# High/low stacks of queries and keys: fourteen of them by DMA inside SBUF instead of TensorE and ScalarE

## The chip, the cores and the metric

One Trainium2 chip, all 8 cores, each with its own four of the 32 sequences. The metric is the device time in microseconds of the slowest core. A program on all cores is measured several times; the profile comes from one more execution, on its slowest core.

## The reference

One pre-norm layer on x of 32 x 256 x 128 (float32). Attention with 16 heads of 8 elements and relative positions:

```python
qkv = layernorm(x) @ W_qkv + b_qkv
q = q / sqrt(8)
score = q·k + q·pe_k[clip(j - i, -64, 64)]
attn = softmax(score)
ctx = attn·v + attn·pe_v[clip(j - i, -64, 64)]
x = x + ctx @ W_out + b_out
```

Then, on layernorm(x), a layer of 8 experts of width 256 of which each token takes its top 2, `silu(x w0) * (x w1) @ wo`, weighted by a softmax over the two gate logits, added to x.

## The kernel before, in words

**Units and slots.** A core has 4 sequences (batches b = 0 to 3). A batch is two units of 8 heads, a unit is 8 slots; a slot holds 32 query rows for 8 heads in two groups of four (g2 = 0, 1). So there are 64 attention slots, 16 a batch. Every engine has its own program, written out by hand as one loop over the slots (`for slot in range(SLOTS)`), with half slots `hs = 2*slot` and `2*slot + 1` for the small steps. Which small step comes at which half slot stands in tables: `PRE` gives it relative to the first slot of the batch (hs = 32 b), `FIRST` sets single ones. Experts begin at slot 28 (`FFN_SLOT`), a half of an expert in each slot, and fill the rest of the kernel beside attention up to slot 63; after that experts run alone.

**One slot.** TensorE makes the scores (L513, two matmuls of K = 128, then L522, sixteen small ones for the relative keys); VectorE takes the maximum (L961); ScalarE the exp (L808, twice); TensorE transposes the probabilities one slot later (L534), ScalarE evacuates them (L816); at slot + 5 TensorE transposes the relative band (`band_transposes`, L547); every fourth slot it does the context (L571 to L577). GpSimd masks far positions (L375).

**The band by way of HBM.** SyncE stores the probabilities of each slot (`store_p`, L299) once their exp is done, and after every second slot, at an even one, waits until the store of the odd slot before has landed and issues four loads (`load_prel`, L309) that read the band back on a skewed pattern. The loads that SyncE issues at slot s hold slots s-2 and s-1; TensorE takes them at slots s+3 and s+4. All of SyncE's DMAs stand in one program order; a wait in it holds everything behind it.

**High and low stacks.** Queries and keys are split into a rounded float32r part (`qk_hi`, ScalarE, L742) and the rest (`qk_lo`, VectorE, L897). The score matmuls contract over 128 rows that hold, for each of four heads, four parts of 8 rows: queries as high, high, low, low and keys as high, low, high, low. `stack` (L460 to L470) makes such a group of four heads on TensorE: two matmuls for queries and two for keys with K = 32, with selection matrices `sel`, into the PSUM bank LX. `take_stack` (L744 to L748) evacuates it on ScalarE into `qk[:, b % 2, g, :, :]`. There are four groups a batch (g = 0, 1 for the first unit, 2, 3 for the second), so 16; the first two go another way at the start (PT, RT). The other fourteen are at these slots of TensorE: batch 0: 0, 2; batch 1: 11, 12, 15, 16; batch 2: 25, 28, 31, 32; batch 3: 41, 44, 47, 48. Many small steps share the bank LX, and TensorE waits (`lx_free`) until the last has been evacuated. GpSimd then multiplies the query part of a group by a mask of its four heads (`build_a2`, L353 to L363, `head4`), four products for each group, at a slot just after; scores of a unit wait for both of its groups and all its products.

Of the kernel before, what the change touches and what calls it, by code (L numbers as in the profile page):

```python
# [15 lines left out]
F32 = mybir.dt.float32  # L16
# [7 lines left out]
P = 128  # L24
# [23 lines left out]
PRE = {"SUMS": -38, "NORM": -34, "ROWS_T": -30, "PROJECT": -26, "HI": -24, "LO": -22, "STACK0": -14, "VALUES": -13,  # L48
       "STACK1": -8, "SPREAD0": -6, "SPREAD1": -4, "STACK2": -2, "STACK3": 0, "SPREAD2": 8, "SPREAD3": 10}
FIRST = {("SUMS", 1): 1, ("NORM", 1): 6, ("ROWS_T", 1): 14, ("PROJECT", 1): 16, ("HI", 1): 18, ("LO", 1): 20,  # L50
         ("VALUES", 1): 19, ("STACK0", 1): 22, ("VALUES", 0): 2, ("STACK2", 0): 0, ("STACK3", 0): 4}
POST = {"CX0": -6, "CX1": 2, "CN_T": 4, "OUT_PROJ": 6, "NORM_2": 9, "XS": 10, "GATE": 12, "GE": 14, "GATE_SUM": 15, "WEIGHTS": 16}
FAR_T, FAR_P = 6, 12
# [35 lines left out]
def layer_program(nc, x, w_qkv, small, sel_in, ek_win, pick_in, w0, w1, wo, out):  # L89
    ctx = ExitStack()  # L90
    with ctx:
# [21 lines left out]
        head4 = sb("head4", [P, GH])  # L113
# [98 lines left out]
        s_oct, s_masks, s_selr, s_sel8 = sem("s_oct"), sem("s_masks"), sem("s_selr"), sem("s_sel8")  # L212
# [7 lines left out]
        s_stk = [sem(f"s_stk{g}") for g in range(4)]  # L220
# [32 lines left out]
        STACK = {before(f"STACK{g}", b): (b, g) for b in range(NB) for g in range(4) if b > 0 or g > 1}  # L253
# [7 lines left out]
        BUILD_A2 = {(before(f"STACK{g}", b) // 2 + 1, g % 2): (UB * b + g // 2, g % 2)  # L261
# [6 lines left out]
        @block.sync  # L268
        def _(sp):
            sp.dma_start(resid[:, 0, :, :], x_v[0]).then_inc(s_x[0], 16)  # L270
            sp.dma_start(small_sb[:, 0:FIRST_COLS], small[:, 0:FIRST_COLS]).then_inc(s_id, 16)
            sp.dma_start(ek_w, ek_win).then_inc(s_ekw, 16)
            sp.dma_start(wqkv_sb[:, :], w_qkv).then_inc(s_wqkv, 16)
            sp.dma_start(sel_f, sel_in.rearrange("p g m -> p (g m)")).then_inc(s_sel, 16)
            sp.dma_start(small_sb[:, FIRST_COLS:SMALL_COLS], small[:, FIRST_COLS:SMALL_COLS]).then_inc(s_small, 16)
            sp.dma_start(resid[:, 1, :, :], x_v[1]).then_inc(s_x[1], 16)


            sp.wait_ge(s_zero, 1)
# [12 lines left out]

            def store_p(s):
                u, n = divmod(s, UH)
                sp.wait_ge(s_exp, NG * (s + 1))
                if u >= 1:
                    sp.wait_ge(s_pr[n // 2], u * 64)
                k0, k1, i0 = near(n)
                sp.dma_start(scr_cols(n, i0, k1 - k0), prob[:, u % 2, n, :, k0:k1]).then_inc(s_pw[n // 2], 16)  # L299

            def load_prel(v, n):

                sp.wait_ge(s_pw[n // 2], v * 32 + 32)
                if v == 0:
                    sp.wait_ge(s_pmargin, 16 * 4)
                else:
                    sp.wait_ge(s_rt_ps, (v - 1) * UH + n + 2)
                for h in range(GH):
                    sp.dma_start(prel[QS * h:QS * h + QS, n:n + 2, :, :].rearrange("p n x i -> p (n x) i"),  # L309
                                 scr_band(n, h)).then_inc(s_pr[n // 2], 16)  # L310

            for slot in range(SLOTS + 1):
                if slot < UH * NU:
                    store_p(slot)
                t = slot - 1
                if 0 <= t < UH * NU and t % 2 == 1:
                    load_prel(t // UH, t % UH - 1)
                for b in range(NB):
                    if slot == ACC_SLOT[NE * b + NE - 1] + 1:
                        sp.wait_ge(s_acc, NC * NE * (b + 1))  # L320
                        sp.dma_start(out_v[b], resid[:, b, :, :]).then_inc(s_out, 16)
            sp.wait_ge(s_out, 16 * NB)

        @block.gpsimd
        def _(gp_):
# [27 lines left out]
            def build_a2(u, g2):  # L353
                b, half = divmod(u, UB)
                g = 2 * half + g2
                gp_.wait_ge(s_stk[g], b + 1)
                if u >= 2:
                    gp_.wait_ge(s_s, UH * (u - 1))
                for k in range(4):
# [3 lines left out]
                                      head4[:, :].unsqueeze(1).to_broadcast([P, R, GH]), ALU.mult).then_inc(s_a2, 1)  # L363
# [69 lines left out]
        def _(pe):  # L433
# [60 lines left out]
            def scores(slot):  # L494
# [133 lines left out]
            stack(0, 0, PT)  # L628
            stack(0, 1, RT)
# [3 lines left out]
            def st_pre(hs):  # L633
# [94 lines left out]
        def _(act):  # L728
# [25 lines left out]
            f(qk[:, 0, 0, 1, :], PT[:, S:2 * S], ACT.Copy).then_inc(s_stk[0], 1)  # L754
# [3 lines left out]
            def st_pre(hs):  # L758
# [4 lines left out]
                if hs in STACK:  # L763
                    take_stack(*STACK[hs])
# [93 lines left out]
        def _(dve):  # L858
# [96 lines left out]
            V.tensor_copy(qk[:, 0, 1, 1, :], RT[:, S:2 * S]).then_inc(s_stk[1], 1)  # L955
# [240 lines left out]
```

## Time and profile before

| what | us |
|---|---|
| median of 3 runs | 272.17 (272.17 to 272.42) |
| the profiled execution | 272.51 |
| its span, first to last instruction, slowest core (core 2) | 270.7 |
| spans of the eight cores | 268.0 to 270.7 |
| TensorE busy | 247.8 |
| VectorE busy | 176.2 |
| ScalarE busy | 142.3 |
| GpSimd busy | 89.0 |

TensorE's busy time counts a stretch in which at least one matmul is under way; a single matmul's duration overlaps its neighbours'. In the views, PE is TensorE, PEld its weight loads, DVE VectorE, ACT ScalarE, POOL GpSimd, SPq SyncE's queue. "L309" is line 309 of the kernel. Issuing a DMA is not counted as busy time of an engine. Where a line has x4, four instructions of the same line are merged, and the time is from the first start to the last end. "[0.91 <-DMA ...]" is the idle time of the engine ahead of the instruction and what ended it.

### The profile page before, as it was taken

How to read it: one execution, taken by the hardware profiler on the slowest of the kernel's cores; microseconds unless marked ns; L12 is line 12 of the kernel's file. 1: busy time of each engine (PE TensorE's matmuls, PEld its weight loads, DVE VectorE, ACT ScalarE, POOL GpSimd, SP SyncE). 2: the span in 40 equal slices, each digit the busy share in tenths (PEclk: the TensorE clock that was granted, in tenths of full speed). 3: DMA queues.
4: the chain of work that ended last, by engine and by line, in shares of the span. 5: the costliest groups of instructions: out<-in, count | busy, mean ns of one | idle time of the engine just before them, and what ended most of it. 6: DMA issues, size and time to landing. Idle time of an engine off the chain costs nothing.

```text
span 270.7 us, 8901 instructions; the slowest of 8 cores (268.0 to 270.7 us)
## 1 busy us (share of the span) xinstructions
PE 247.8 (92%) x3470; PEld 209.1 (77%) x3470; DVE 176.2 (65%) x422; ACT 142.3 (53%) x321; POOL 89.0 (33%) x159
## 2 busy tenths in 40 slices
PE   6759979998898898999999999999999999888993
PEld 2337657786677687888998898888988889877993
DVE  4977754575576679447674686365657555379883
ACT  1135654746456475756575757575757572322220
POOL 4506999698022344702123154311111210010000
PEclk9765888999999999999999999999999999999999
DMA  6993543543455454434353444444444442000000
GB/s 120 268 281 107 114 102 74 116 118 71 101 107 118 87 105 80 75 71 91 63 91 59 88 91 96 75 90 90 73 76 88 92 92 41 2 0 4 19 2 19
DMA packets 42473, 23.40 MB, mean 86 GB/s; under 512 B 8512, under 2 KB 41664, under 8 KB 42432
## 3 DMA queue, kind: packets, MB, share of 16 engines
q1 hardware_dynamic: 42432, 22.84, 39.8%
q8 instruction: 28, 0.46, 0.8%
q14 instruction: 13, 0.11, 0.3%
HBM read 13.19 MB, written 9.63 MB: 84 GB/s over the span
## 4 chain that ended last, share of the span: by engine, by line
PE 68%; DMA 11%; DVE 10%; SPq 4%; issue 4%; ACT 2%; DVEq 0%; ACTq 0%
PE o_b L612 11%; PE pt_b L534 7%; PE s_b L522 6%; DMA pscr<-prob 6%; PE h_b L598 5%; PE rt_b L571 5%; PE s_b L513 4%; DMA prel<-pscr 4%; PE h_b L600 4%; PE h_b L599 4%; PE rt_b L547 4%; SPq L309 4%; PE rt_b L574 2%; DVE nmax L961 2%; PE lx_b L465 2%
## 5 line engine op out<-in xcount | busy, mean ns | idle before, releaser
L961 DVE TENSOR_REDUCE nmax<-s_b 128x2 f32<-128x512 f32 x50 | 34.5, 689 | 41.7 <-PE s_b L522 41.6
L808 ACT ACTIVATE prob<-s_b,nmax 128x256 f32<-128x256 f32 x100 | 42.0, 471 | 35.5 <-DVE nmax L961 35.5
L375 POOL TENSOR_TENSOR pm<-pT,tri 128x256 f32<-128x256 f32 x32 | 23.4, 732 | 91.6 <-ACT pT L816 89.7
L816 ACT ACTIVATE pT<-pt_b 128x512 f32<-128x512 f32 x64 | 38.3, 599 | 12.6 <-PE pt_b L534 11.2
L534 PE MATMUL pt_b<-small_sb,prob 128*128 128x128 f32 x256 | 39.8, 280 | 0.0
L612 PE MATMUL o_b<-wo_sb,ffn 128*128 128x128 f32 x256 | 34.2, 276 | 3.5 <-DVE resid L1053 3.4
L361 POOL TENSOR_TENSOR a<-qk,head 128x256 fp32r<-128x256 f32 x56 | 32.6, 614 | 10.1 <-ACT qk L748 10.1
L612 PEld LDWEIGHTS o_b<-wo_sb,ffn 128*128 128x128 f32 x256 | 31.2, 191 | 4.5 <-DVE ffn L1042 3.7
L598 PE MATMUL h_b<-xw_hi,w_hi 128*128 128x256 f32 x100 | 31.8, 318 | 0.0
L534 PEld LDWEIGHTS pt_b<-small_sb,prob 128*128 128x128 f32 x256 | 31.1, 146 | 0.4 <-issue 0.2
L547 PE MATMUL rt_b<-small_sb,prel 128*128 128x128 f32 x128 | 25.2, 279 | 4.2 <-DMA prel<-pscr 3.5
L824 ACT ACTIVATE rT<-rt_b 128x256 f32<-128x256 f32 x41 | 15.7, 384 | 25.2 <-PE rt_b L547 25.2
L513 PE MATMUL s_b<-qk,a 128*128 128x256 f32 x100 | 24.8, 330 | 3.8 <-DVE qk L955 3.4
L600 PE MATMUL h_b<-xw_hi,w_lo 128*128 128x256 f32 x100 | 28.2, 282 | 0.0
L599 PE MATMUL h_b<-xw_lo,w_hi 128*128 128x256 f32 x100 | 28.0, 280 | 0.0
L522 PE MATMUL s_b<-ek,a 64*32 64x72 f32 (+15 forms) x800 | 23.3, 291 | 0.0
L571 PE MATMUL rt_b<-pT,val 128*32 128x128 f32 x512 | 20.4, 275 | 1.8 <-issue 1.0
L839 ACT ACTIVATE ffn<-h_b 128x512 f32<-128x512 f32 x25 | 15.0, 601 | 11.2 <-PE h_b L600 11.2
L547 PEld LDWEIGHTS rt_b<-small_sb,prel 128*128 128x128 f32 x128 | 15.4, 142 | 6.7 <-issue 5.6
L598 PEld LDWEIGHTS h_b<-xw_hi,w_hi 128*128 128x128 f32 x100 | 18.8, 188 | 2.2 <-issue 0.7
L1036 DVE SCALAR_TENSOR_TENSOR ffn<-ffn,h_b 128x512 f32<-128x512 f32 x25 | 17.0, 681 | 5.2 <-ACT ffn L839 5.2
L1053 DVE SCALAR_TENSOR_TENSOR resid<-o_b,wf,resid 128x128 f32<-128x128 f32 x64 | 19.3, 343 | 1.3 <-PE o_b L612 1.3
(157 smaller groups left out, 489.6 us busy)
## 6 DMA issues: line engine op xcount, KB each, us to landing
prel<-pscr SPq DMA_DIRECT2D x128, 64.0 KB, 2.9
pscr<-prob SPq DMA_DIRECT2D x32, 160.0 KB, 3.0
pscr<-prob SPq DMA_DIRECT2D x16, 128.0 KB, 3.1
pscr<-prob SPq DMA_DIRECT2D x16, 96.0 KB, 3.1
prob<-w SPq DMA_DIRECT2D x1, 1024.0 KB, 11.1
ffn<-w SPq DMA_DIRECT2D x1, 1024.0 KB, 13.5
resid<-x SPq DMA_DIRECT2D x4, 128.0 KB, 5.9
out<-resid SPq DMA_DIRECT2D x4, 128.0 KB, 2.5
```

Source lines behind the costliest of these rows:

```text
L513: mm(o[:, g2, 0:S], a2[:, u % 2, g2, QS * n:QS * n + QS, :].rearrange("p q h -> p (q h)"), qk[:, b % 2, 2 * half + g2, 1, :], start=True, ...
L522: last = mm(o[32 * i:32 * i + 32, g2, k0:k0 + width], a1[rows, u % 2, oct_, :, :].rearrange("p q h -> p (q h)"), ek[rows, c, j0:j0 + width ...
L534: last = tr(PT[:, S * g2 + P * kc:S * g2 + P * kc + P], prob[:, v % 2, n, g2, P * kc:P * kc + P], ident)
L547: last = tr(RT[:, P * g2:P * g2 + P], prel[:, n, g2, :], ident)
L571: mm(o_of(g2, m), val[:, b % 2, kc, UH * half + GH * g2 + m, :], pT[:, k, :, g2, kc, m, :], start=(kc == 0), stop=False)
L598: mm(o_m, w01_hi[:, i, e, cols], xw_hi[:, b % 2, :], start=True, stop=False)
L599: mm(o_m, w01_hi[:, i, e, cols], xw_lo[:, b % 2, :], start=False, stop=False)
L600: last = mm(o_m, w01_lo[:, i, e, cols], xw_hi[:, b % 2, :], start=False, stop=True)
L612: last = mm(OB[:, D * c:D * c + D], act_of[j % RING][:, S * m + P * c:S * m + P * c + P], wo_sb[:, e, m, :], start=(m == 0), stop=(m == NM ...
L808: f(prob[:, u % 2, n, g2, :], logits(slot)[:, g2, 0:S], ACT.Exp, bias=nmax[:, slot % 2, g2:g2 + 1], scale=1.0).then_inc(s_exp, 1)
L816: f(pT[:, hu % 2, hp, :, :, :, :].rearrange("p x c h q -> p (x c) h q"), PT[:, :].rearrange("p (a q h) -> p a h q", a=NG * NC, h=GH), ACT. ...
L961: V.tensor_reduce(nmax[:, slot % 2, :], logits(slot)[:, :, 0:S], AX.X, ALU.max, negate=True).then_inc(s_mx, 1)
```

## The change

The fourteen groups after the first two are no longer made by TensorE and ScalarE. SyncE writes each with six DMAs from `qk_hi` and `qk_lo` straight into `qk`, 32 partitions each, rows of 2 KB (the first and the last) or 1 KB. The rows of a group are then ordered by part (32 rows of each part) and no longer by head, so GpSimd's products take another mask, `head_part`, which VectorE makes once with a reduction ahead of the first `shifted_keys`. In SyncE's loop a group comes after the store and, at an even slot, after the four loads. The slots of SyncE: batch 0: 0, 1; batch 1: 11, 12, 13, 14; batch 2: 23, 24, 26, 27; batch 3: 39, 40, 42, 43. GpSimd's products stay at their slots for batches 2 and 3 (26, 29, 32, 33 and 42, 45, 48, 49), move from 1, 3 to 3, 4 in batch 0 and from 12, 13, 16, 17 to 13, 14, 16, 17 in batch 1. The first two groups stay as they are, with a semaphore of their own. The waits that protect `qk_hi` and `qk_lo` from being overwritten now look at the DMAs' landings.

```diff
-PRE = {"SUMS": -38, "NORM": -34, "ROWS_T": -30, "PROJECT": -26, "HI": -24, "LO": -22, "STACK0": -14, "VALUES": -13,
-       "STACK1": -8, "SPREAD0": -6, "SPREAD1": -4, "STACK2": -2, "STACK3": 0, "SPREAD2": 8, "SPREAD3": 10}
+PRE = {"SUMS": -38, "NORM": -34, "ROWS_T": -30, "PROJECT": -26, "HI": -24, "LO": -22, "STACK0": -18, "VALUES": -13,
+       "STACK1": -16, "SPREAD0": -6, "SPREAD1": -4, "STACK2": -12, "STACK3": -10, "SPREAD2": 8, "SPREAD3": 10}
-         ("VALUES", 1): 19, ("STACK0", 1): 22, ("VALUES", 0): 2, ("STACK2", 0): 0, ("STACK3", 0): 4}
+         ("VALUES", 1): 19, ("STACK0", 1): 22, ("STACK1", 1): 24, ("STACK2", 1): 26, ("STACK3", 1): 28, ("VALUES", 0): 2, ("STACK2", 0): 0, ("STACK3", 0): 2}
+A2_AT = {0: (None, None, 3, 4), 1: (-3, -2, 0, 1), 2: (-6, -3, 0, 1), 3: (-6, -3, 0, 1)}
...
+        def stacked(b, g):
+            return 96 * (b + 1) if g > 1 else 96 * b
...
-        STACK = {before(f"STACK{g}", b): (b, g) for b in range(NB) for g in range(4) if b > 0 or g > 1}
+        STACK = {before(f"STACK{g}", b) // 2: (b, g) for b in range(NB) for g in range(4) if b > 0 or g > 1}
...
-        BUILD_A2 = {(before(f"STACK{g}", b) // 2 + 1, g % 2): (UB * b + g // 2, g % 2)
+        BUILD_A2 = {(UB * UH * b + A2_AT[b][g], g % 2): (UB * b + g // 2, g % 2)
...
+            def stack(b, g):
+                sp.wait_ge(s_hi, b + 1)
+                sp.wait_ge(s_lo, b + 1)
+                if b >= 2:
+                    sp.wait_ge(s_s, UB * UH * (b - 1))
+                rows, k = slice(32 * g, 32 * g + 32), b % 2
+                sp.dma_start(qk[0:32, k, g, :, :].bitcast(F32), qk_hi[rows, k, :, :].bitcast(F32)).then_inc(s_stk[g], 16)
+                sp.dma_start(qk[32:64, k, g, 0, :].bitcast(F32), qk_hi[rows, k, 0, :].bitcast(F32)).then_inc(s_stk[g], 16)
+                sp.dma_start(qk[32:64, k, g, 1, :].bitcast(F32), qk_lo[rows, k, 1, :].bitcast(F32)).then_inc(s_stk[g], 16)
+                sp.dma_start(qk[64:96, k, g, 0, :].bitcast(F32), qk_lo[rows, k, 0, :].bitcast(F32)).then_inc(s_stk[g], 16)
+                sp.dma_start(qk[64:96, k, g, 1, :].bitcast(F32), qk_hi[rows, k, 1, :].bitcast(F32)).then_inc(s_stk[g], 16)
+                sp.dma_start(qk[96:128, k, g, :, :].bitcast(F32), qk_lo[rows, k, :, :].bitcast(F32)).then_inc(s_stk[g], 16)
...
                     load_prel(t // UH, t % UH - 1)
+                if slot in STACK:
+                    stack(*STACK[slot])
...
             def build_a2(u, g2):
-                gp_.wait_ge(s_stk[g], b + 1)
+                gp_.wait_ge(s_stk[g], stacked(b, g))
+                gp_.wait_ge(s_head, 1)
...
-                                      head4[:, :].unsqueeze(1).to_broadcast([P, R, GH]), ALU.mult).then_inc(s_a2, 1)
+                                      head_part[:, :].unsqueeze(1).to_broadcast([P, R, GH]), ALU.mult).then_inc(s_a2, 1)
...
             def scores(slot):
                 if n == 0:
-                    pe.wait_ge(s_stk[2 * half], b + 1)
-                    pe.wait_ge(s_stk[2 * half + 1], b + 1)
+                    if u == 0:
+                        pe.wait_ge(s_stk_boot, 2)
+                    else:
+                        pe.wait_ge(s_stk[2 * half], stacked(b, 2 * half))
+                        pe.wait_ge(s_stk[2 * half + 1], stacked(b, 2 * half + 1))
...
-                if hs in STACK:
-                    lx_free()
-                    stack(*STACK[hs])
...
             def hi_parts(b):
                 if b >= 2:
-                    act.wait_ge(s_stk_ps, (b - 1) * 4)
+                    act.wait_ge(s_stk_ps, 2)
+                    for g in range(4):
+                        if stacked(b - 2, g):
+                            act.wait_ge(s_stk[g], stacked(b - 2, g))
...
-            def take_stack(b, g):
-                act.wait_ge(s_stk_ps, b * 4 + g + 1)
-                if b >= 2:
-                    act.wait_ge(s_s, UB * UH * (b - 1))
-                f(qk[:, b % 2, g, :, :], LX[:, :].rearrange("p (w s) -> p w s", w=2), ACT.Copy).then_inc(s_stk[g], 1)
...
+            V.tensor_reduce(head_part[:, :], oct16.rearrange("p (s h) -> p h s", h=GH), AX.X, ALU.add).then_inc(s_head, 1)
```

## Rows read from the trace of the kernel before

**Rows 1.** The page's busy time, first line: share of the span and instructions.

```profile
PE 247.8 (92%) x3470; PEld 209.1 (77%) x3470; DVE 176.2 (65%) x422; ACT 142.3 (53%) x321; POOL 89.0 (33%) x159
```

**Rows 2.** Stretches: us, busy PE PEld DVE ACT POOL; granted clock, DMA share, GB/s.

```profile
70.00:94.00 24.00, 21.10 (x372) 16.53 (x356) 15.75 (x34) 13.28 (x31) 6.18 (x10) 1.00 0.50 104
...
107.00:135.00 28.00, 27.96 (x420) 24.73 (x427) 16.94 (x35) 17.77 (x42) 7.93 (x13) 1.00 0.40 77
```

**Rows 3.** The chain that ended last, in order of time: start, us, what.

```profile
29.87 2.98 DMA pscr<-prob
...
51.95 3.56 DMA pscr<-prob
...
55.53 0.32 SPq L309
...
57.37 2.92 DMA pscr<-prob
...
61.62 5.11 DMA prel<-pscr
```

**Rows 4.** SyncE's queue in order of time: start, us, line, operation, count.

```profile
27.29 1.86 SPq L309 DMA_DIRECT2D prel<-pscr  x4
...
67.58 1.75 SPq L309 DMA_DIRECT2D prel<-pscr  x4
...
99.71 2.54 SPq L309 DMA_DIRECT2D prel<-pscr  x4
...
120.18 1.86 SPq L309 DMA_DIRECT2D prel<-pscr  x4
```

**Rows 5.** TensorE in order of time: where it takes loaded bands (L547).

```profile
72.31 0.41 PE L547 MATMUL rt_b<-small_sb,prel 128*128 128x128 f32 x2 [0.91 <-DMA prel<-pscr]
...
108.85 0.38 PE L547 MATMUL rt_b<-small_sb,prel 128*128 128x128 f32 x2
...
131.30 0.38 PE L547 MATMUL rt_b<-small_sb,prel 128*128 128x128 f32 x2
```

**Rows 6.** Line L309, the loads: issue in ns, min/median/max, then landing.

```profile
L309 SPq DMA_DIRECT2D prel<-pscr x128: 320/431/3404, 27.3 to 225.4; - x128
...
DMA to landing us min/median/max: 1.9/2.9/5.1
```

**Rows 7.** TensorE in order of time: stacks, what follows, scores of slots 8, 16.

```profile
24.72 0.58 PE L465 MATMUL lx_b<-qk_hi,sel 32*128 32x256 f32 x1
...
25.87 0.47 PE L534 MATMUL pt_b<-small_sb,prob 128*128 128x128 f32 x1
...
38.92 0.54 PE L513 MATMUL s_b<-qk,a 128*128 128x256 f32 x2
...
60.93 0.48 PE L513 MATMUL s_b<-qk,a 128*128 128x256 f32 x2
...
110.17 0.38 PE L465 MATMUL lx_b<-qk_hi,sel 32*128 32x256 f32 x1
...
110.83 0.39 PE L598 MATMUL h_b<-xw_hi,w_hi 128*128 128x256 f32 x1
```

**Rows 8.** Groups by line and shape: busy us, mean ns | idle before.

```profile
L748 ACT ACTIVATE qk<-lx_b 128x512 fp32r<-128x512 f32 x14 | 8.4, 597 | 1.4 <-PE lx_b L466 1.4
...
L936 DVE TENSOR_REDUCE head<-small_sb 128x4 f32<-128x128 f32 x1 | 0.3, 277 | 0.0
```

**Rows 9.** GpSimd in order of time: mask products of unit 1 and unit 2.

```profile
32.77 2.33 POOL L361 TENSOR_TENSOR a<-qk,head 128x256 fp32r<-128x256 f32 x4
...
56.97 2.32 POOL L361 TENSOR_TENSOR a<-qk,head 128x256 fp32r<-128x256 f32 x4
```

**Rows 10.** Score matmuls (L513) of core 6 by stretch, with the granted clock.

```profile
core 6: us, PE busy (x) PEld busy (x), PEclk, DMA share, GB/s
...
58.70:71.80 13.10, 2.21 (x8) 1.43 (x9) 0.74 0.37 81
71.80:82.50 10.70, 1.93 (x9) 1.23 (x9) 1.00 0.52 109
```

More of the change, by code:

```diff
@@ L112, in layer_program @@
         oct16, oct8 = sb("oct16", [P, 16]), sb("oct8", [P, 8])
-        head4 = sb("head4", [P, GH])
+        head4, head_part = sb("head4", [P, GH]), sb("head_part", [P, GH])
         w01_hi = sb("w01_hi", [P, 2, NE, HID], F32R)
@@ L211, in layer_program @@
         s_zero, s_pmargin, s_mh, s_ekt = sem("s_zero"), sem("s_pmargin"), sem("s_mh"), sem("s_ekt")
-        s_oct, s_masks, s_selr, s_sel8 = sem("s_oct"), sem("s_masks"), sem("s_selr"), sem("s_sel8")
+        s_head, s_oct, s_masks, s_selr, s_sel8 = sem("s_head"), sem("s_oct"), sem("s_masks"), sem("s_selr"), sem("s_sel8")
         s_e = [sem(f"s_e{c}") for c in range(NC)]
@@ L219, in layer_program @@
         s_hi, s_lo, s_stk_ps, s_v_ps, s_v = (sem(n) for n in ("s_hi", "s_lo", "s_stk_ps", "s_v_ps", "s_v"))
-        s_stk = [sem(f"s_stk{g}") for g in range(4)]
+        s_stk_boot, s_stk = sem("s_stk_boot"), [sem(f"s_stk{g}") for g in range(4)]
         s_sp_ps, s_a1, s_a2 = sem("s_sp_ps"), sem("s_a1"), sem("s_a2")
@@ L458, in project, with stack @@
                     lx_taken.append((s_qk32, b * 2 + 2))
-            def stack(b, g, o=LX):
-                pe.wait_ge(s_hi, b + 1)
-                pe.wait_ge(s_lo, b + 1)
+            def stack(g, o):
+                pe.wait_ge(s_hi, 1)
+                pe.wait_ge(s_lo, 1)
                 rows = slice(32 * g, 32 * g + 32)
                 for w in range(2):
-                    mm(o[:, S * w:S * w + S], sel[rows, 2 * w, :], qk_hi[rows, b % 2, w, :], start=True, stop=False)
-                    last = mm(o[:, S * w:S * w + S], sel[rows, 2 * w + 1, :], qk_lo[rows, b % 2, w, :],
+                    mm(o[:, S * w:S * w + S], sel[rows, 2 * w, :], qk_hi[rows, 0, w, :], start=True, stop=False)
+                    last = mm(o[:, S * w:S * w + S], sel[rows, 2 * w + 1, :], qk_lo[rows, 0, w, :],
                               start=False, stop=True)
                 last.then_inc(s_stk_ps, 1)
-                if o is LX:
-                    lx_taken.append((s_stk[g], b + 1))
             def spread(u, k, o=LX):
@@ L627, in _ @@
             pe.wait_ge(s_selr, NG + 1)
-            stack(0, 0, PT)
-            stack(0, 1, RT)
+            stack(0, PT)
+            stack(1, RT)
             spread(0, 0, OB)
@@ L753, in _ @@
             act.wait_ge(s_masks, 2)
-            f(qk[:, 0, 0, 1, :], PT[:, S:2 * S], ACT.Copy).then_inc(s_stk[0], 1)
+            f(qk[:, 0, 0, 1, :], PT[:, S:2 * S], ACT.Copy).then_inc(s_stk_boot, 1)
             for h in range(GH):
@@ L762, in st_pre @@
                     take_xnT(ROWS_T[hs])
-                if hs in STACK:
-                    take_stack(*STACK[hs])
                 if hs == FAR_T:
@@ L894, in lo_parts @@
                 if b >= 2:
-                    dve.wait_ge(s_stk_ps, (b - 1) * 4)
+                    dve.wait_ge(s_stk_ps, 2)
+                    for g in range(4):
+                        if stacked(b - 2, g):
+                            dve.wait_ge(s_stk[g], stacked(b - 2, g))
                     dve.wait_ge(s_sp_ps, (b - 1) * UB * 2)
@@ L954, in _ @@
             take_spread(0, 1, HP[:, 0, :])
-            V.tensor_copy(qk[:, 0, 1, 1, :], RT[:, S:2 * S]).then_inc(s_stk[1], 1)
+            V.tensor_copy(qk[:, 0, 1, 1, :], RT[:, S:2 * S]).then_inc(s_stk_boot, 1)
             def max_of(slot):
```

## The prediction

> **What bounds the kernel now.** I read four views, in this order. First the page's busy shares and the table by stretch. TensorE is busy 92% of the span [rows 1], but evenly it is not: 27.96 of 28 us between 107 and 135 us, 21.10 of 24 between 70 and 94 [rows 2]. The first stretch lies in the stage from slot 28 on, where expert work fills every slot; the second is attention alone. Two stages, two limits, and each edit has to be priced in its own.
>
> Second, for the attention stage, the chain of waits. It runs through SyncE's queue: a store of an odd slot (3.56 us to its landing), load issues of 0.32 us and more, the next odd store (2.92), a load (5.11) [rows 3]. SyncE's own program goes round: odd store, wait for it to land, four loads, next odd store at once. The queue in order of time shows the same: a group of loads starts at 67.58 and takes 1.75, the store behind it goes out at 57.37, 0.10 us after the loads of 55.53 end [rows 3, 4]. TensorE feels it where it takes the loaded bands: at 72.31 it has sat idle 0.91 us for a landing [rows 5]. Of the twelve load groups up to slot 24 I count eight with under 0.7 us between landing and use.
>
> Third, the same two views later. The loads issued from 99.71 (for slots 26 and 27) have their last issue 0.43 before their end at 102.25, so at 101.8; with the median landing of 2.9 us [rows 6] they are there at 104.7, and TensorE takes them at 108.85 [rows 5]: 4.1 us of slack. For slots 32 and 33 the same sum, from 120.18 [rows 4] to 131.30 [rows 5], gives 6.8. There SyncE has room and TensorE has none.
>
> **The change, part by part.**
>
> *Fourteen stacks leave TensorE.* A stack is four matmuls. At full clock it holds TensorE from 110.17 to 110.83, 0.66 us; at the half clock of the start from 24.72 to 25.87, 1.15 us [rows 7]. Seven lie at slot 28 or later, where TensorE is the bound; seven in the stage that SyncE paces, where after slot 2 they cover only waiting.
>
> *Fourteen evacuations leave ScalarE*, 8.4 us in all [rows 8]. It is busy 17.77 of 28 us in the expert stage [rows 2], so I cost them at nothing; TensorE is the cover, and what they delayed in its order is small beside 0.66 a stack.
>
> *One reduction joins VectorE before the first scores*, like the one of 277 ns [rows 8], on the chain that leads to them: +0.3 (0 to 0.3).
>
> *Eighty-four DMAs join SyncE's queue*, six a group. The unknown is the issue time from SBUF to SBUF at 32 rows each. The nearest rows are the loads: 431 ns at the median [rows 6], four of them and their gaps 1.75 us [rows 4]. They have 128 rows. I take 0.45 with the gap, 2.7 us a group. No row has 32-row transfers, so the lower end is nothing (removing no work, they can't gain); the upper is 6 x 0.48 and one long issue, the worst of which took 3404 ns [rows 6]. The Trainium skill (DMA: Bandwidth & Descriptors, "Issuing engines are not separate DMA queues") says that the time to initiate a DMA is usually small relative to the DMA itself. By that rule a group would cost SyncE next to nothing and the sum would be that of the first rival. The trace has 1.75 us of issues beside a 2.9 us landing, which is not small, and I go by it.
>
> *Where they fall in SyncE's order.* The group of an odd slot comes between the odd store and its landing: a wait of about 3.1 us covers 2.7, but the even store (0.4) must go out too, so about 0.4 sticks out where the landing is short (0 to 0.8). The group of an even slot comes after the four loads and ahead of the next odd store, with nothing above it: all 2.7 us join the loop.
>
> - Slots 0 and 1 (batch 0). TensorE loses two stacks of 1.15 us, but SyncE issues twelve DMAs from about 21.2 to 27.0. The first loads, at 27.29 [rows 4], would go at 27.5 and end at 29.4; the store at 29.87 [rows 3], which waited for an exp, then follows at once. Gain 0.4 (from +0.5 to -2.3, the whole of both stacks).
> - Slots 11 to 14 (batch 1). Even slots 12 and 14 add 5.4, slot 13 adds 0.4, slot 11 nothing (its landing is the 3.56). The loads for slots 14 and 15, those of 67.58, move by 5.8, and TensorE already waits for them at 72.31. From there to slot 24 the loop is SyncE's, so nothing is regained: +5.8 (0 to +8).
> - A new wait in GpSimd. The second mask product of unit 2 waits for the group of slot 12: issued 57.3 to 60.0, landed at 62.5, four products in 2.32 us [rows 9], ready at 64.8, where TensorE starts on slot 16 at 60.93 [rows 7]. That is +3.9 at slot 16; it runs beside the 5.8, which comes three slots on and covers it. Behind it on GpSimd stand masks that are used only at slot 21. For unit 1 the products move behind one mask and two weight splits, 3.0 us, from 35.1 [rows 9] to 38.1, and are used by slot 8 at 38.92 [rows 7]: nothing, at worst 1 us.
> - Slots 23 to 27 (batch 2). Two even and two odd groups, 5.4 + 0.8 = 6.2, against 4.0 us of slack: +2.2 (0 to +4.5).
> - Slots 39 to 43 (batch 3). SyncE gets late by 3 us at most, against 5 to 6 of slack: nothing.
> - From slot 32 on five stacks leave a bound TensorE: 5 x 0.66 = -3.3 (the two of slots 28 and 31 are eaten by the wait before).
>
> Sum: 0.3 - 0.4 + 5.8 + 2.2 - 3.3 = +4.6 us. The profiled execution took 272.51 (span 270.7 and 1.8 around it), so 277.1 by its own time; it lies 0.34 above the median of 272.17, and against the median the forecast is **276.8 us**.
>
> **The rivals.**
>
> *Faster: issues are cheap (0.30).* At 0.12 us an issue a group costs 0.7: slots 12 and 14 add 1.4, batch 2 stays inside its slack, the start gains 1.4 less the reduction's 0.3, and all seven late stacks count, -4.6. Sum -4.3, 267.9 us. It decides below about 1.7 us a group, 0.28 an issue, where the line through the two sums crosses zero. For it: a quarter of the rows of a load. Against: stores and loads of different sizes all take about 0.4 to issue.
>
> *The queue holds back (0.12).* Twelve of SyncE's 192 stores and loads take over 1 us to issue. In the tight slots 48 new issues would bring three more, each some 1.2 us longer, in the loop itself: 276.8 + 3.6 = 280.4.
>
> *The clock falls (0.07).* A TensorE that waits longer may lose its clock. On core 6 eight score matmuls (four slots) take 13.1 us at a granted clock of 0.74, against 10.7 at 1.00 [rows 10]: +2.4, 279.2. The Trainium skill (TensorE: Matmul & The Clock Gate, "What's actually happening") has the slow state as the default, which activity lifts. Against: core 2, whose waits I went through, keeps 1.00 from 70 us on [rows 2].
>
> *No gain among the experts (0.08).* Scores, maximum, exp, next scores is a chain through VectorE and ScalarE; if it binds once the stacks are gone, the 3.3 do not come: 280.1. Against it stand the 27.96 of 28 us.
>
> **How the numbers follow.** The forecast case has 0.43, its own range 274 to 279.5 by the bounds above. The range must reach into the fast rival at one end and the queue at the other: 268.3 to 281.5. A measurement here tells 0.2%, about 0.5 us, from no change. Faster by more: the first rival's 0.30 and 0.02 of the forecast's tail. Within it: 0.07, the ground between the two. Slower: 0.61.
>
> **What would show it.** Right: SyncE's groups of six last 2.5 to 2.9 us; the odd stores behind slots 12 and 14 go out that much later; TensorE idles for bands or for the product of slot 16, some 5 us in all between 60 and 80 us, and again near slot 31; the stretch from 107 on stays full, and each late slot that had a stack is 0.66 shorter. Wrong: groups under 1.7 us, an odd store that is not late, or TensorE at slot 24 no later than now.

## The result and the profile after

The changed kernel takes **303.41 us** (median of 4 runs, 302.93 to 305.02) against 272.3 (4 runs, 272.17 to 272.91): ratio 1.1148, 95% interval 1.1102 to 1.1194. It is slower, as forecast, but by 31 us and not by 4.6. The forecast's range ended at 281.5. The direction was right, the size was not, and neither were two steps of the working behind it (the issue time, and what covers the odd groups).

The page of the changed kernel (its profiled execution took 303.67, its span on the slowest core, now core 6, 301.6): the line that answers to [rows 1], then the chain that ended last, by engine and by line.

```profile
PE 246.5 (82%) x3414; PEld 208.6 (69%) x3414; DVE 173.6 (58%) x423; ACT 136.4 (45%) x307; POOL 89.1 (30%) x159
...
PE 42%; SPq 28%; DMA 12%; DVE 8%; issue 6%; ACT 2%; POOL 0%; DVEq 0%; ACTq 0%; POOLq 0%
```

Every engine has less to do or the same, and the span is 31 us longer. The chain says who took it: SyncE's queue has 28% of the chain, some 84 us. On the page of before it has 4%, and TensorE 68%.

SyncE's queue in order of time over slots 12 to 15 of batch 1, the stretch that answers to 67.58 in [rows 4]. L324 to L329 are the six DMAs of a group, L304 the stores, L314 the loads.

```profile
63.12 1.88 SPq L314 DMA_DIRECT2D prel<-pscr  x4
65.10 0.51 SPq L324 DMA_DIRECT2D qk<-qk_hi  x1
65.65 0.59 SPq L325 DMA_DIRECT2D qk<-qk_hi  x1
...
68.18 0.59 SPq L329 DMA_DIRECT2D qk<-qk_lo  x1
68.87 0.53 SPq L304 DMA_DIRECT2D pscr<-prob  x1
69.50 0.51 SPq L324 DMA_DIRECT2D qk<-qk_hi  x1
...
73.29 0.53 SPq L304 DMA_DIRECT2D pscr<-prob  x1
73.92 3.29 SPq L314 DMA_DIRECT2D prel<-pscr  x4
77.30 0.51 SPq L324 DMA_DIRECT2D qk<-qk_hi  x1
...
81.08 2.75 SPq L304 DMA_DIRECT2D pscr<-prob  x2
84.95 1.75 SPq L314 DMA_DIRECT2D prel<-pscr  x4
...
128.90 3.04 SPq L314 DMA_DIRECT2D prel<-pscr  x4
...
190.10 3.09 SPq L314 DMA_DIRECT2D prel<-pscr  x4
```

The last two rows are loads of batches 2 and 3 and are used further down. Read the others as a clock with no pauses. From 63.12 to 81.6 SyncE never waits: each DMA of a group takes 0.59 us (the first 0.51) and the next starts 0.04 later, so a group fills 65.10 to 68.77, about 3.7 us. A store takes 0.38 us to issue elsewhere and 0.53 right behind a group. The chain of waits runs through exactly these rows, issue after issue, from 63.12 to the landing of the loads of 84.95:

```profile
68.18 0.59 SPq L329
68.78 0.05 issue
68.87 0.53 SPq L304
```

TensorE's side, in order of time: the scores of slot 16 (L536), a band (L570, which was L547) in the same batch, one after batch 2's groups and one after batch 3's. The first two answer to 60.93 in [rows 7] and 72.31 in [rows 5].

```profile
72.89 0.77 PE L536 MATMUL s_b<-qk,a 128*128 128x256 f32 x2 [4.15 <-POOL a L383]
...
88.52 0.66 PE L570 MATMUL rt_b<-small_sb,prel 128*128 128x128 f32 x2 [4.87 <-DMA prel<-pscr]
...
134.50 0.66 PE L570 MATMUL rt_b<-small_sb,prel 128*128 128x128 f32 x2 [7.05 <-DMA prel<-pscr]
...
195.79 0.41 PE L570 MATMUL rt_b<-small_sb,prel 128*128 128x128 f32 x2 [4.30 <-DMA prel<-pscr]
```

The view of waits sums up the bands: 31.5 us of TensorE's idle time, eight times, ended by a load's landing. Setting the start of each slot's scores (core 6) against the same slot of before (core 2) gives where the delay arises: 4.5 us by slot 6, 13.8 more from slot 12 to 22, 8.4 more from 22 to 34, then 0.8 back by slot 47, and 4.7 lost by slot 50. From there to the end nothing changes.

The stretches of core 6 say the same: us, busy time and count by engine, granted clock, DMA share, GB/s. Set them beside [rows 2].

```profile
66.00:106.00 40.00, 28.39 (x448) 22.58 (x451) 17.16 (x38) 15.06 (x33) 13.95 (x24) 0.79 0.40 95
...
157.00:190.00 33.00, 32.79 (x496) 28.90 (x495) 23.65 (x61) 20.44 (x49) 9.29 (x16) 1.00 0.37 87
```

In 66 to 106 TensorE works 71% of the time, at a mean granted clock of 0.79 of the 2.4 GHz level; in 157 to 190 it is full again, at 1.00.

### The profile page after: what moved, and what is told of

The parts are those of the page before. It is cut to its first block, busy times and chain, and to the rows that moved or that the text cites. A ratio compares the mean times of both kernels' runs of the same rounds, so it can differ in the third digit from the quotient of the medians.

```text
span 301.6 us, 8859 instructions; the slowest of 8 cores (288.7 to 301.6 us)
## 1 busy us (share of the span) xinstructions
PE 246.5 (82%) x3414; PEld 208.6 (69%) x3414; DVE 173.6 (58%) x423; ACT 136.4 (45%) x307; POOL 89.1 (30%) x159
## 4 chain that ended last, share of the span: by engine, by line
PE 42%; SPq 28%; DMA 12%; DVE 8%; issue 6%; ACT 2%; POOL 0%; DVEq 0%; ACTq 0%; POOLq 0%
SPq L314 10%; PE o_b L635 7%; DMA pscr<-prob 6%; DMA prel<-pscr 5%; PE pt_b L557 5%; PE s_b L545 4%; PE rt_b L594 3%; PE h_b L621 3%; PE rt_b L570 3%; SPq L326 3%; PE s_b L536 3%; SPq L327 3%; PE h_b L623 3%; PE h_b L622 3%; SPq L304 2%
## 5 line engine op out<-in xcount | busy, mean ns | idle before, releaser
L570 PE MATMUL rt_b<-small_sb,prel 128*128 128x128 f32 x128 | 27.0, 296 | 32.9 <-DMA prel<-pscr 31.5
L831 ACT ACTIVATE pT<-pt_b 128x512 f32<-128x512 f32 x64 | 38.3, 598 | 30.5 <-PE pt_b L557 29.1
L557 PE MATMUL pt_b<-small_sb,prob 128*128 128x128 f32 x256 | 43.1, 296 | 0.8 <-ACT pT L831 0.8
L570 PEld LDWEIGHTS rt_b<-small_sb,prel 128*128 128x128 f32 x128 | 16.2, 151 | 36.1 <-issue 28.5
L383 POOL TENSOR_TENSOR a<-qk,head_part 128x256 fp32r<-128x256 f32 x56 | 32.6, 613 | 22.2 <-DMA qk<-qk_lo 22.2
L557 PEld LDWEIGHTS pt_b<-small_sb,prob 128*128 128x128 f32 x256 | 33.8, 155 | 1.9 <-ACT prob L823 1.3
L536 PE MATMUL s_b<-qk,a 128*128 128x256 f32 x100 | 26.2, 346 | 8.1 <-POOL a L383 4.2
L545 PE MATMUL s_b<-ek,a 64*32 64x72 f32 (+15 forms) x800 | 24.3, 301 | 0.0
L536 PEld LDWEIGHTS s_b<-qk,a 128*128 128x128 f32 x100 | 16.6, 208 | 10.2 <-issue 4.5
```

What stands on the lines that cost most here:

```text
L383: gp_.tensor_tensor(a2[:, u % 2, g2, cols, :], qk[:, b % 2, g, 0, cols].bitcast(F32).unsqueeze(2).to_broadcast([P, R, GH]), head_part[:, : ...
L536: mm(o[:, g2, 0:S], a2[:, u % 2, g2, QS * n:QS * n + QS, :].rearrange("p q h -> p (q h)"), qk[:, b % 2, 2 * half + g2, 1, :], start=True, ...
L545: last = mm(o[32 * i:32 * i + 32, g2, k0:k0 + width], a1[rows, u % 2, oct_, :, :].rearrange("p q h -> p (q h)"), ek[rows, c, j0:j0 + width ...
L557: last = tr(PT[:, S * g2 + P * kc:S * g2 + P * kc + P], prob[:, v % 2, n, g2, P * kc:P * kc + P], ident)
L570: last = tr(RT[:, P * g2:P * g2 + P], prel[:, n, g2, :], ident)
L831: f(pT[:, hu % 2, hp, :, :, :, :].rearrange("p x c h q -> p (x c) h q"), PT[:, :].rearrange("p (a q h) -> p a h q", a=NG * NC, h=GH), ACT. ...
```

## The experiments

Ratios are against the kernel before on the same chip. The chip of m1, e1, e3 and e5 had a median of before of 274.9 us, those of the others 270.9 to 271.4; absolute times of different chips are not compared.

**1. What one issue costs (m1).** The kernel before, and behind its end nine bursts of six DMAs on SyncE, each burst waiting for its landing:

```diff
+            for i, (k, g) in enumerate(places):
+                sp.dma_start(qk[32:64, k, g, 0, :].bitcast(F32), qk_hi[0:32, k, 0, :].bitcast(F32)).then_inc(s_bench[0], 16)
+            sp.wait_ge(s_bench[0], 96)
...
```

> The kernel before, and behind its last output nine bursts of six DMAs each on SyncE, each burst waited for before the next. Nothing in the layer itself changes, so the span grows by the bursts alone, 9 x (6 x 0.3 to 0.65 us + 2 to 3 us of landing) = 35 to 60 us. In the changed kernel a DMA of the stacks holds SyncE 0.59 us and 0.04 of gap where a load holds it 0.43. What decides that is open. Theory A, the path: SBUF to SBUF costs about 0.6 at any row size and number (bursts 1, 2, 3, 4 and 7 alike), HBM on one side 0.4. Theory B, the rows: 32 rows of 1 KB cost 0.6 on every path, 128 rows less. Theory C, the bytes a row: 64-byte rows are cheap, 2 KB rows dear.

Issue time in ns, min/median/max of each burst: inside SBUF with 32 rows of 1 KB (L330), of 2 KB (L333), 128 rows (L336), 32 rows of 64 B (L339); then HBM to SBUF (L342), SBUF to HBM (L345), both with 32 rows of 1 KB; inside SBUF again, from another tile (L348); and the kernel's own band load (L352) and a store with 128 rows (L356).

```profile
L330 SPq DMA_DIRECT2D qk<-qk_hi x6: 590/592/607, 272.8 to 276.0; - x6
...
L333 SPq DMA_DIRECT2D qk<-qk_hi x6: 507/590/592, 277.8 to 280.9; - x6
...
L336 SPq DMA_DIRECT2D qk<-qk_hi x6: 532/601/602, 282.9 to 286.1; - x6
...
L339 SPq DMA_DIRECT2D qk<-qk_hi x6: 556/592/592, 288.2 to 291.3; - x6
...
L342 SPq DMA_DIRECT2D prel<-w_qkv x6: 311/418/423, 293.0 to 295.6; - x6
...
L345 SPq DMA_DIRECT2D pscr<-qk_hi x6: 308/421/422, 298.8 to 301.0; - x6
...
L348 SPq DMA_DIRECT2D prel<-wqkv_sb x6: 517/591/592, 302.5 to 305.6; - x6
...
L352 SPq DMA_DIRECT2D prel<-pscr x6: 322/432/434, 307.5 to 309.8; - x6
...
L356 SPq DMA_DIRECT2D pscr<-qk_hi x6: 347/447/456, 313.3 to 315.6; - x6
```

Two levels of the median, and what parts them is the path: 0.59 to 0.60 us with both ends in SBUF, in five bursts, and 0.42 to 0.45 with one end in HBM, in four (core 2 of one run). Four times the rows change 0.01, and 32 times the bytes a row nothing. The forecast asked "32 rows or 128", which was the wrong question.

**2. SyncE's queue alone (e1, e17).** The kernel before, all stacks on TensorE, and 84 small DMAs inside SBUF, six behind each of the changed kernel's slots. Nobody waits for them. In e1 each group waits for the one before the last; in e17 for nothing.

```diff
+                if slot in EXTRA:          # the fourteen slots of the change
+                    extra(EXTRA.index(slot))
```

> The kernel before, all its stacks on TensorE, with six DMAs more on SyncE at each of the 14 places of the change. They copy 128 or 256 bytes a row from a constant tile into one that nobody reads, so no engine waits for them and they move almost no bytes (0.02 of those of the change). Queue theory (the 84 issues in SyncE's program order delay the stores and loads behind them): 84 x 0.63 = 53 us of SyncE, 300 to 310 us, as the changed kernel or a little more, since no stack has left TensorE. Rival, the data (3.6 MB more on the DMA engines): 272 to 275. Rival, the new waits for the stacks (mask products, scores of a unit): 272 to 275.

Two runs, 296.5 and 315.9 us, before 274.9: far above the 272 to 275 of both rivals, but too far apart for a size, so it was made again without its own waits. That one moves still fewer bytes, 32 or 64 a row.

> The kernel before with 84 small DMAs inside SBUF, six behind each of the changed kernel's slots, that nobody waits for and that wait for nothing. All stacks stay on TensorE. Queue theory: SyncE alone gives most of the delay: ratio 1.07 to 1.09 (+20 to +24). If the waits for the stacks' data carry a large part, it is below 1.06.

296.45 us, ratio 1.0927 (1.0828 to 1.1025): +25.1 us, where the changed kernel on the same chip (experiment 4) has +30.3. So about four fifths of the loss come with no stack moved, no product waiting and no byte of queries or keys copied. What makes the other 5 us is not shown. The starts of the scores (median of the eight cores, one profiled execution of each kernel) say only where they arise: batch 1 costs 9.7 us here and 13.0 in the changed kernel, batch 3 1.2 and 4.3, and batch 2 about the same in both.

Matmuls are slower here, too. TensorE runs the same 3470 as before, and its busy time is 8 us above the 247.8 of [rows 1]; how much of it is in the 25 us is not shown:

```profile
PE 255.8 (87%) x3470; PEld 216.7 (73%) x3470; DVE 175.2 (59%) x422; ACT 143.2 (48%) x321; POOL 89.3 (30%) x159
```

**3. Fewer issues, the same bytes (e6).** The change with high and low in one tile, so that one DMA writes the query and the key part of 32 rows: four a group, 64 KB each.

```diff
-                sp.dma_start(qk[0:32, k, g, :, :].bitcast(F32), qk_hi[rows, k, :, :].bitcast(F32)).then_inc(s_stk[g], 16)
...
+                for part, (q_lo, k_lo) in enumerate(((0, 0), (0, 1), (1, 0), (1, 1))):
+                    flat = qk_parts[rows, k, :, :, :].rearrange("p w e s -> p (w e) s")
+                    first, step = q_lo, 2 + k_lo - q_lo
+                    sp.dma_start(qk[32 * part:32 * part + 32, k, g, :, :].bitcast(F32),
+                                 flat[:, first:first + step + 1:step, :].bitcast(F32)).then_inc(s_stk[g], 16)
```

> The change with four DMAs a group instead of six; each moves both parts of one source (high and low lie in one tile here), same slots, same bytes. Queue theory: issue time goes by count, 4 x 0.63 = 2.5 us a group instead of 3.75, so the delay falls by more than a third, since the slack eats a larger share: 285 to 294 us, groups of 2.5 us in SyncE's queue. Rival A (bytes or rows written decide): the groups still take 3.7 us and the time stays at 300 to 306. By the forecast's own sum (2.7 us a group gave +4.6) this run would be at 277.

280.94 us, ratio 1.034 (1.0296 to 1.0383): +9.2, below the range expected. SyncE's queue at slots 12 and 13:

```profile
59.48 2.51 SPq L327 DMA_DIRECT2D qk<-qk_parts  x4
62.08 0.52 SPq L304 DMA_DIRECT2D pscr<-prob  x1
62.70 2.50 SPq L327 DMA_DIRECT2D qk<-qk_parts  x4
...
65.91 1.86 SPq L314 DMA_DIRECT2D prel<-pscr  x4
```

The count decides the issue time, not the bytes: 2.5 us a group. Fourteen groups shorter by 1.25 us are 17.5 us of SyncE's time, and 21 us of the kernel's (30.3 less 9.2). That is more than the issues themselves can give back. TensorE's busy time falls with them, from 247.1 to 241.7 us for the same 3414 matmuls (median of the eight cores, in both cases), as its granted clock is higher (0.945 to 0.969 against 0.915 to 0.937); how much of that is in the 21 is not shown. And this is nearly the forecast's own case: it took 2.7 us a group and got +4.6, where 2.5 us a group cost 9.2. So a wrong issue time is not its only fault.

**4. One stage at a time (e9, e8, e15, e3, e16).** Only the groups named are by DMA, the rest stay on TensorE and ScalarE at the slots of before:

```diff
-        STACK = {before(f"STACK{g}", b) // 2: (b, g) for b in range(NB) for g in range(4) if b > 0 or g > 1}
+        STACK = {11: [(1, 0)], 12: [(1, 1)], 13: [(1, 2)], 14: [(1, 3)]}      # e8; the others alike
```

Batch 0:

> Only the two groups of batch 0 (slots 0 and 1) are written by DMA. Queue theory: the twelve issues take 7.5 us of SyncE instead of the 5.4 of the forecast, so the first loads start near 31.9 instead of 27.3 us and slot 6 starts 4.5 us late, and nothing behind it gives that back: ratio 1.013 to 1.018 (+3.5 to +4.8). The forecast's term for it was -0.4, ratio 0.9985. Rival: the freed TensorE and the slack of slots 8 to 10 give it back: ratio 1.000 to 1.005.

Batch 1:

> Only the four groups of batch 1 (slots 11 to 14) are written by DMA; the rest stays on TensorE. If the delays of the stages add up (score starts of the changed kernel were later by 4.5 us after slots 0 and 1, 13.8 more after slots 11 to 14, 8.4 more after slots 23 to 27), this run is 11 to 14 us above the kernel before: ratio 1.04 to 1.05. The rival is that a delay is partly given back behind the stage by the slack of slots 24 to 30: ratio 1.02 to 1.03. The forecast's term was 5.8, ratio 1.021.

Batch 2:

> Only batch 2's four groups (slots 23 to 27) are written by DMA. In the changed kernel's trace the scores got 8.4 us later in this stage. If the stages add up: +7 to +10, ratio 1.027 to 1.036. With the bands' slack of 2.5 to 4 us in the kernel before still unspent it may be less. The forecast's term was +2.2 and two stacks' 1.3 of gain at most, ratio 1.005 to 1.008.

Batch 3:

> Only the four groups of batch 3 go by DMA (slots 39, 40, 42, 43 of SyncE), the other ten stay on TensorE and ScalarE. Queue theory: 24 issues are 15 us in five slots of 3 us, beside 5 us of slack; TensorE waits at slot 47 for the load of slots 42/43, the changed kernel lost 3.8 us there, 4 stacks give back 2.6: 272.5 to 275. Data rival: this stage has the idlest DMA engines, so the stacks' 2.6 us come through: 269 to 270.5. My forecast's own terms gave 269.6 here (nothing for the queue).

All but batch 3:

> The changed kernel without the groups of batch 3, which stay on TensorE. If batch 3's groups cost the same in place as alone (+3.7), this run is 3 to 5 us faster than the changed kernel, ratio 1.095 to 1.105. If the forecast's nothing were right, it would be 0.66 a stack slower than the changed kernel, ratio 1.12 or more.

And the changed kernel beside the last and batch 2's:

> The changed kernel once more, beside the others on the same chip: ratio 1.11 to 1.12.

| groups by DMA | ratio (95%) | us | forecast's term |
|---|---|---|---|
| batch 0 | 1.0154 (1.0107 to 1.0202) | +4.2 | -0.4 |
| batch 1 | 1.0516 (1.0472 to 1.0561) | +14.0 | +5.8 |
| batch 2 | 1.0319 (1.0264 to 1.0374) | +8.6 | +2.2 |
| batch 3 | 1.0133 (1.0079 to 1.0188) | +3.7 | 0 |
| all but batch 3 | 1.0955 (1.0928 to 1.0982) | +25.9 | |
| all (the change) | 1.1117 (1.1076 to 1.1159) | +30.3 | |

The us are the ratio times the median of before on that chip. In the table's last column the gain of the late stacks (-3.3) is not shared out. The four stages alone add up to 30.5, and the whole is 30.3; taking batch 3 out of the whole gives back 4.4, and alone it costs 3.7. So the loss is, within the 1 to 1.5 us by which each of these terms is uncertain, a sum of four local ones: what one stage loses the next ones do not give back. Batch 3 alone, the term that the forecast put at nothing, on core 4: SyncE at slots 42 to 44, and TensorE at the band.

```profile
158.76 0.77 SPq L312 DMA_DIRECT2D pscr<-prob  x1
159.65 0.51 SPq L332 DMA_DIRECT2D qk<-qk_hi  x1
...
164.05 2.08 SPq L322 DMA_DIRECT2D prel<-pscr  x4
```

```profile
168.39 0.41 PE L581 MATMUL rt_b<-small_sb,prel 128*128 128x128 f32 x2 [2.10 <-DMA prel<-pscr]
```

The groups of slots 42 and 43 stand one behind the other with only a store between (this is the fastest of the ten runs; the median lost more). Two neighbours spend the 5 us of slack together.

**5. Even and odd slots (e10, e11).** Of batch 1 only slots 12 and 14 by DMA, or only 11 and 13.

```diff
+        STACK = {12: [(1, 1)], 14: [(1, 3)]}      # e10
+        STACK = {11: [(1, 0)], 13: [(1, 2)]}      # e11
```

> Of batch 1 only the groups of the even slots 12 and 14 are written by DMA. The forecast took an even group to join SyncE's loop whole, so two of 3.75 us give +7.5, ratio 1.027 (1.022 to 1.031); with the delays of a longer stage one behind the other it is that sum, with free time between slots 12 and 14 less.

> Of batch 1 only the groups of the odd slots 11 and 13 are written by DMA. The forecast hid them under the odd store's landing and let 0.4 us of slot 13 stick out: ratio 1.001. With what the changed kernel's trace shows (group 3.75 us, even store behind it 0.53, landing 2.1) 2.2 us of each stick out: +2 to +4.4, ratio 1.008 to 1.016. Rival: place in the loop does not matter and the odd pair costs as much as the even pair, ratio 1.025 or more.

Even: 1.0221 (1.0174 to 1.0268), +6.0 of 7.5 us of queue, the low end of what was expected. Odd: 1.0174 (1.0139 to 1.0209), +4.7, above what was expected. The forecast's rule (an even group joins the loop whole) holds for four fifths, and its cover for the odd ones does not hold. SyncE in the odd run, core 2, around the group of slot 11:

```profile
50.44 0.38 SPq L312 DMA_DIRECT2D pscr<-prob  x1
50.91 0.62 SPq L332 DMA_DIRECT2D qk<-qk_hi  x1
...
54.11 0.59 SPq L337 DMA_DIRECT2D qk<-qk_lo  x1
54.79 0.53 SPq L312 DMA_DIRECT2D pscr<-prob  x1
55.42 2.46 SPq L322 DMA_DIRECT2D prel<-pscr  x4
```

Here the odd store takes 3.3 us to land, at 53.7; the loads that wait for it go out at 55.42, 1.7 late, and at slot 13 2.3 late: 4.0 together. In the changed kernel the store of slot 13 (68.87) lands faster:

```profile
L304 SPq DMA_DIRECT2D pscr<-prob x1: 528/528/528, 68.9 to 68.9; - x1
...
DMA to landing us min/median/max: 2.1/2.1/2.1
```

So at slot 13 the cover is 2.1 us and not 3.1, and the loads of 73.92 are 2.9 us late. There is a group right ahead of this store, but that alone does not make a landing short: the fourteen stores behind a group in this trace take 2.0 to 4.1 us to land (the one of 81.08 takes 3.9), those right behind loads 1.9 to 4.3 (core 6). Even and odd alone add up to 10.7, the four together cost 14.0. The shorter cover at slot 13 can explain 1 of these 3 us; what the rest is stays open.

**6. Another queue (e5).** All 84 DMAs issued by GpSimd, ahead of its work of the slot:

```diff
-                sp.dma_start(qk[0:32, k, g, :, :].bitcast(F32), qk_hi[rows, k, :, :].bitcast(F32)).then_inc(s_stk[g], 16)
+                gp_.dma_start(qk[0:32, k, g, :, :].bitcast(F32), qk_hi[rows, k, :, :].bitcast(F32)).then_inc(s_stk[g], 16)
```

> The changed kernel with the same 84 DMAs at the same slots, issued by GpSimd instead of SyncE. Same bytes, same destinations, same waits for them. Queue theory: SyncE's stores and loads go back to their pace of before and the 31 us shrink by more than half, to 268 to 285, depending on what an issue costs GpSimd (no row shows it; its mask products and far masks then stand behind the issues). Data rival: 295 or more, as the same bytes move at the same slots. Waits rival: about 300.

285.03 us, ratio 1.0354 (1.0314 to 1.0394): +9.7. SyncE no longer carries the copies, but GpSimd needs 0.50 us an issue, and its products for slot 16 now stand behind three groups. GpSimd in order of time, and TensorE waiting for it:

```profile
62.42 0.54 POOL L433 DMA_DIRECT2D qk<-qk_hi  x1
...
65.42 2.32 POOL L376 TENSOR_TENSOR a<-qk,head_part 128x256 fp32r<-128x256 f32 x4
...
69.38 0.59 POOL L433 DMA_DIRECT2D qk<-qk_hi  x1
...
72.43 2.32 POOL L376 TENSOR_TENSOR a<-qk,head_part 128x256 fp32r<-128x256 f32 x4
```

```profile
75.00 0.77 PE L547 MATMUL s_b<-qk,a 128*128 128x256 f32 x2 [10.49 <-POOL a L376]
```

One wait of 10.49 us is most of the loss; the same product makes TensorE wait once more, 2.8 us, for the first unit that needs one. The queue is another, the mechanism the same: issues stand ahead of something that is due.

**7. Only where there is room (e4, e7, e12).** Late groups only, spread out. On SyncE six, one in four slots; on GpSimd seven, each the last thing in its slot; then those seven with four DMAs each.

```diff
+        STACK = {30: [(2, 2)], 34: [(2, 3)], 38: [(3, 0)], 42: [(3, 1)], 46: [(3, 2)], 50: [(3, 3)]}      # e4, SyncE
+        STACK = {25: [(2, 1)], 28: [(2, 2)], 30: [(2, 3)], 38: [(3, 0)], 40: [(3, 1)], 43: [(3, 2)], 45: [(3, 3)]}      # e7, e12, GpSimd
```

> Only six groups are written by SyncE's DMAs, one at each of slots 30, 34, 38, 42, 46 and 50; the other ten stay on TensorE. Queue theory (what counts is 3.75 us of SyncE per group against the slack it meets): at slot 30 and later SyncE's loop has about 3.4 us free in each pair of slots and its loads are 4 to 5 us early, so one group in four slots is absorbed; TensorE, the bound there, gets rid of 6 x 0.66 = 4.0 us. About 4 us faster than before, ratio 0.985 (0.982 to 0.993). Rival A (any SBUF-to-SBUF stack harms, by a cost that lies in the DMA itself and not in the queue's position): slower by a seventh of the 31 us for each, ratio above 1.02. Rival B (chain of scores binds among the experts, stacks off TensorE gain nothing): ratio 1.000 within 0.3%.

> Seven late groups are issued by GpSimd, each last in its slot (25, 28, 30, 38, 40, 43, 45); the rest stays on TensorE. GpSimd issues one in 0.50 us, 3.0 us a group, and is busy a third of the span. Queue theory: SyncE is not touched, GpSimd has room at these slots, TensorE loses up to 7 x 0.66 = 4.6 us: ratio 0.984 (0.981 to 0.993), the same as or slightly better than the six groups on SyncE. Rival A (GpSimd's masks and products become late again, as they did by 12 us at slot 16): ratio above 1.01, with TensorE waiting for a mask at slots 26 to 48. Rival B (no gain among the experts): 1.000 within 0.3%.

> The seven late groups issued by GpSimd, with four DMAs a group instead of six (high and low in one tile, as in the kernel with four DMAs on SyncE). GpSimd spends 2.0 us a group instead of 3.0. If its issues still cost something there, this run is faster than with six, ratio 0.980 to 0.986; if what is left of the 4.6 us is lost elsewhere, the same as with six, 0.986 to 0.990.

Ratios: 0.9912 (0.9879 to 0.9945), 0.9879 (0.9848 to 0.991), 0.9854 (0.9827 to 0.9881). All three are faster than both kernels, by 0.9 to 1.5%, with 1 outside each interval. The last takes 266.96 us against 271.15, 4.0 us for seven stacks: 0.57 each. Its interval overlaps that of e7, so that four DMAs beat six here is not shown. On SyncE the six late groups gave 2.4 us where 4.0 were hoped for. The group of slot 30 is as long as ever, and TensorE does not wait for it (core 4):

```profile
105.69 1.87 SPq L322 DMA_DIRECT2D prel<-pscr  x4
107.67 0.61 SPq L332 DMA_DIRECT2D qk<-qk_hi  x1
...
111.48 0.59 SPq L337 DMA_DIRECT2D qk<-qk_lo  x1
112.17 1.06 SPq L312 DMA_DIRECT2D pscr<-prob  x2
```

The store of slot 31 goes out 4.4 us after its exp, and its band lands 3.7 us before TensorE takes it. In e12 TensorE is as full as in [rows 2], with seven stacks less to do in the whole kernel:

```profile
107.00:135.00 28.00, 27.82 (x427) 24.49 (x427) 16.97 (x35) 17.78 (x41) 9.66 (x17) 1.00 0.39 99
```

## Why the prediction was wrong, point by point

- **What bounds each stage: right.** SyncE's loop up to slot 24, TensorE from slot 28 on, and the slack of 4 to 6 us between them. The gains of experiment 7 all lie beyond that loop. But the losses do not all lie in it: batch 3's arises where TensorE was the bound, once the groups had spent SyncE's slack.
- **Issue time, "I take 0.45 with the gap, 2.7 us a group": the step that failed first.** It is 0.59 and 0.04, 3.7 us. Its source, the rows of the loads, does not bear on it, because their path is another (experiment 1). The upper bound, too, was taken from them (6 x 0.48), so the range was built on the same mistake. The Trainium skill (DMA: Bandwidth & Descriptors, "Issuing engines are not separate DMA queues") has the time to initiate a DMA as usually small relative to the DMA. The forecast went against it on the row of the loads, and the trace does more so: six issues take 3.7 us and each lands in about 2 us.
- **Odd groups hidden, 0.4 sticking out at slot 13 and nothing at 11: failed.** They stick out by 3.4 (slot 11: landed at 59.7 by its 2.9 us, loads at 63.12, one issue of the group took 1.70) and 2.9 (slot 13). A group of 3.7 and a store of 0.5 do not fit under a wait of 3.1, and the wait itself is not a fixed 3.1: at slot 13 it was 2.1.
- **Batch 1, +5.8: measured +14.0.** The rows of core 6 give it term by term: two even groups 3.8 + 3.8, two odd ones 3.4 + 2.9, together 13.9. That this meets 14.0 to 0.1 is partly luck, as one issue of 1.70 is in it, and neither the long loads of 73.92 nor the landings that were shorter or longer than before are. The form of the sum was right, "from there nothing is regained" too; 2.2 of the miss are the even groups' issues, 5.9 the odd ones.
- **The start, -0.4: measured +4.2.** Twelve issues and the stores between them run from 21.84 to 31.76, and the first loads go at 31.87 where the forecast had 27.5. The forecast had placed them in the right order and sized them with 0.45; one of them took 1.66. Its bounds for the term ran from a loss of 0.5 to a gain of 2.3, although no wait of SyncE covers twelve issues in a row.
- **Batch 2, +2.2: measured +8.6.** The form was that of the forecast, what the four groups add less 4.0 of slack, but they add more than its 6.2. The loads of slots 26 and 27 go out at 128.90, 29.2 behind the 99.71 of [rows 4], where the scores of slot 29 are 18.3 behind: 10.9 us, of which the slack takes 4.0 and TensorE waits 7.05.
- **Batch 3, 0: measured +3.7 alone and 4.4 in place.** "Late by 3 us at most" holds for the loads of slots 38 to 41 (2.1 and 2.9 by the same reckoning). Those of slots 42 and 43 go out at 190.10, 34.7 behind the row of before that stands below, where the scores of slots 45 to 47 are 25.9 behind: 8.8 late, against 5.3 of slack between landing and use in the kernel before. For batch 3 the forecast did not form the sum that it had formed for batch 2.

```profile
155.41 1.85 SPq L309 DMA_DIRECT2D prel<-pscr  x4
```

- **GpSimd's product at slot 16, +3.9 and covered: right, by the chain.** The wait is there, 4.15 us long (the products end at 72.6, TensorE waits to 72.89), and the chain does not run through it: from 63.12 to 84.95 it is SyncE alone, and the store of slot 16, whose exp ends at 75.8, stands behind the one of 81.08.
- **The late stacks, 0.66 each: somewhat less.** 0.40, 0.47 and 0.57 us each in e4, e7 and e12, where they are taken off with little in the way. In the changed kernel only 0.8 of the 3.3 us is to be seen (slots 34 to 47); where TensorE waits for bands, a stack less is a longer wait.
- **The clock (a rival at +2.4): a part, not priced.** Spans of all cores come with mean granted clocks of 0.915 to 0.937, against 0.959 to 1.000 before. TensorE's busy time is only 1.3 us below [rows 1] although fourteen stacks of about 0.66, 9 us, are gone; an estimate from these is some 8 us of longer matmuls. Experiment 2 has the same 8 us with all stacks in place (255.8 against 247.8). It comes where TensorE waits, 0.79 in 66 to 106 us against 1.00 in 157 to 190. No run holds the clock fixed, so how much of the 31 it is stays open.
- **The rivals.** "The queue holds back" (280.4) looked at the right queue, but only at long issues on top of 0.45; the ordinary ones were what was long. The fast rival, under 0.28 us an issue, was off by a factor of two, and had 0.30 of the chance because the unknown was treated as one that could go either way.

In one sentence: 84 issues of 0.63 us are 53 us more in a queue that had little or no room at their places, and those issues alone, with nobody waiting for them, make about four fifths of the loss.

## What to carry to other kernels

Before DMAs are added to a queue, find the issue time of the same path, inside SBUF or with an end in HBM, and multiply by the count; if no row has it, allow for more than the nearest row and not only for less. Then put the product against the slack at that very place, one sum for all groups between two points of slack, and do not count on a landing to cover them by its median: it may be the short one (2.0 to 4.1 us here). Moving work off the bounding engine paid here (1.5%) only where both the giving engine was the bound and the receiving queue had room; at the other places the same move cost 1.3 to 5% a stage.

## What was not expected of the hardware

- A DMA with both ends in SBUF takes SyncE 0.59 to 0.60 us to issue (0.58 to 0.59 on cores 5 and 7), whether 32 or 128 rows, 64 B or 2 KB each; one with an end in HBM 0.42 to 0.45. Copies of one burst started 0.63 us apart.
- GpSimd issues the same copies in 0.50 us; with the strided source of e12 the median is 0.54.
- A store took 0.53 us to issue right behind such a copy, and 0.38 at the median of all stores.
- A single issue takes far longer now and then: in the changed kernel's core 6 six of the 84 copies took 1.25 to 1.70 us.
- The median landing of the stores fell from 3.0 to 2.4 us on the profiled cores, although 84 DMAs more went through. Over the eight cores it is 2.15 for stores right behind a group and 2.4 for those right behind loads, where the latter had 3.25 before. So the order of the queue is at most a part of it, and the rest is not explained.
